# Rotary positions in the causal attention stage: a permutation matmul against a second set of projected weights, and where the even and odd heads are split

## The diff under test

The permutation matmul is gone. The weights hold, beside those of q and k, the same columns with the halves of each head exchanged, so `project` computes each of q and k twice from the convolved input: once for the cosine and once for the sine. VectorE multiplies each bank by its table and, after each sine product, adds it to q or k (`then`). The `project` of a half has 8 tiles of q and k of two matrix products each and 4 of v; before it had 4 of two products, 4 of v and 4 of one product. `qx` and `kx` are made at the start of `maxima`, as the cross attention of the kernel already does it: ScalarE writes the even heads, VectorE the odd ones, each for all 1024 tokens at once, and TensorE, VectorE's reductions and GpSimd's spreading of v follow. The loaded weights grow from 768 KB to 1280 KB and the 64 KB of `swap` are not loaded.

```diff
@@ project
-                if t.needs is not None:
-                    pe.wait_ge(taken[tiles[t.needs].engine].sem, taken[tiles[t.needs].engine].at(count[t.needs]))
...
                 if t.engine == name:
                     eng.wait_ge(summed.sem, summed.at(n + 1))
                     t.take(eng, ps[0:t.rows, n % banks, 0:t.cols]).then_inc(taken[name].sem, 1)
-                elif name == "act":
-                    for copy in t.copies:
-                        eng.wait_ge(taken[t.engine].sem, taken[t.engine].at(count[n]))
-                        copy(eng).then_inc(followed.sem, 1)
+                    if t.then:
+                        eng.wait_ge(taken[name].sem, taken[name].at(count[n]))
+                        t.then(eng).then_inc(followed.sem, 1)
@@ attention
-        if not job.masked:
-            job.qx = k.sb("qx", [P, 2, C, T], ctx=ctx)
-            job.kx = k.sb("kx", [P, 2, C, nk], ctx=ctx)
+        job.qx = k.sb("qx", [P, 2, C, T], ctx=ctx)
+        job.kx = k.sb("kx", [P, 2, C, nk], ctx=ctx)
@@ maxima
         def _(act):
-            for job in to_mask:
+            for job in jobs:
                 act.activation(job.qx[:, 0], job.q, ACT.Copy, scale=k.heads[:, 0:1]).then_inc(masked_act.sem, 1)
                 act.activation(job.kx[:, 0], job.kk, ACT.Identity, scale=k.heads[:, 2:3],
                                bias=k.heads[:, 4:5]).then_inc(masked_act.sem, 1)
...
-                if to_mask and (t, o, groups[0]) == (0, 0, 0):
+                if (t, o, groups[0]) == (0, 0, 0):
                     pe.wait_ge(masked_act.sem, masked_act.at(2 * e + 2))
                     pe.wait_ge(masked_dve.sem, masked_dve.at(2 * e + 2))
...
         def _(dve):
-            for job in to_mask:
+            for job in jobs:
                 dve.tensor_scalar(job.qx[:, 1], job.q, k.heads[:, 1:2], None, ALU.mult).then_inc(masked_dve.sem, 1)
                 dve.tensor_scalar(job.kx[:, 1], job.kk, k.heads[:, 3:4], k.heads[:, 5:6], ALU.mult, ALU.add)\
                    .then_inc(masked_dve.sem, 1)
@@ decoder
-            w = k.sb("w_attn", [P, C, 3 * D], ctx=c1)
-            swap = k.sb("swap", [P, P], ctx=c1)
+            w = k.sb("w_attn", [P, C, 5 * D], ctx=c1)
...
@@ causal_batch
-        crossed = k.sb("crossed_qk", [P, 2, C, W], ctx=c2)
+        turned = k.sb("turned_qk", [P, 2, C, T], ctx=c2)
...
-            for n, dst in enumerate((q, kk)):
+            for n, (dst, table, into) in enumerate(((q, 0, None), (turned[:, 0], 1, q), (kk, 0, None),
+                                                    (turned[:, 1], 1, kk))):
                 for m in range(C):
                     prods = [(w[:, c, n * D + m * P:n * D + (m + 1) * P], hc[:, c, cols]) for c in range(C)]
-                    tiles.append(Tile(prods, "dve", rotate(dst[:, m, cols], crossed[:, n, m, :], cols)))
+                    x, y = dst[:, m, cols], into[:, m, cols] if into else None
+                    tiles.append(Tile(prods, "dve", lambda e, bank, x=x, table=table, cols=cols:
+                                      e.tensor_tensor(x, bank, rope[:, table, cols], ALU.mult),
+                                      then=(lambda e, x=x, y=y: e.tensor_tensor(y, y, x, ALU.add)) if into else None))
             for t in range(4 * h, 4 * h + 4):
-                prods = [(hc[:, c, t * P:(t + 1) * P], w[:, c, 2 * D:3 * D]) for c in range(C)]
+                prods = [(hc[:, c, t * P:(t + 1) * P], w[:, c, 4 * D:5 * D]) for c in range(C)]
                 tiles.append(Tile(prods, "act", copy_to(v[:, t, :]), cols=D))
-            for n, (dst, masked) in enumerate(((q, query), (kk, key))):
-                for m in range(C):
-                    x = dst[:, m, cols]
-                    tiles.append(Tile([(swap[:], crossed[:, n, m, :])], "dve", add_bank(x), needs=first + n * C + m,
-                                      copies=[masked(x, m, cols, par) for par in range(2)]))
@@ lay_out
-    a["ffn_attn"] = rows_first(np.concatenate([wq, wk, wv], axis=1))
-    a["swap"] = np.eye(P, dtype=np.float32)[np.arange(P) ^ half]
+    def turn(w):
+        return w.reshape(D, H, 2, half)[:, :, ::-1, :].reshape(D, D)
+
+    a["ffn_attn"] = rows_first(np.concatenate([wq, turn(wq), wk, turn(wk), wv], axis=1))
...
-    sign = np.where(np.arange(DK) < half, 1.0, -1.0)
+    sign = np.where(np.arange(DK) < half, -1.0, 1.0)
```

More of the change, by code:

```diff
@@ L285, with __init__ @@
 class Tile:
-    def __init__(self, products, engine, take, rows=P, cols=W, copies=(), chunk=None, after=0, needs=None,
+    def __init__(self, products, engine, take, rows=P, cols=W, then=None, chunk=None, after=0, needs=None,
                  completes=None):
         self.products, self.engine, self.take, self.rows, self.cols = products, engine, take, rows, cols
-        self.copies, self.chunk, self.after, self.needs, self.completes = copies, chunk, after, needs, completes
+        self.then, self.chunk, self.after, self.needs, self.completes = then, chunk, after, needs, completes
 def signals_taken(k):
@@ L411, in project @@
     went_by.passed(len(beside))
-    followed.passed(sum(len(t.copies) for t in tiles))
+    followed.passed(sum(1 for t in tiles if t.then))
     for name in taken:
@@ L1048, in __init__ @@
     def __init__(self, q, kk, v, out):
-        self.q, self.kk, self.v, self.out, self.masked = q, kk, v, out, False
+        self.q, self.kk, self.v, self.out = q, kk, v, out
 def attention(k, jobs, nk, causal, recip, lag, wo, ctx):
@@ L1230, in maxima @@
     NJ = len(jobs)
-    to_mask = [job for job in jobs if not job.masked]
     fills = []
@@ L1257, in _ @@
         def _(pool):
-            if to_mask:
-                pool.wait_ge(masked_act.sem, masked_act.at(2 * NJ))
-                pool.wait_ge(masked_dve.sem, masked_dve.at(2 * NJ))
+            pool.wait_ge(masked_act.sem, masked_act.at(2 * NJ))
+            pool.wait_ge(masked_dve.sem, masked_dve.at(2 * NJ))
             for e, job in enumerate(jobs):
@@ L1335, in maxima @@
         c2.pop_all().close()
-    masked_act.passed(2 * len(to_mask))
-    masked_dve.passed(2 * len(to_mask))
+    masked_act.passed(2 * NJ)
+    masked_dve.passed(2 * NJ)
     v_spread.passed(NJ * (H // 4 + 1) + (1 if nk < P else 0))
@@ L1395, in decoder @@
             norm(k, H2, HN, weight=vec[:, :, 0], bias=vec[:, :, 1],
-                 loads=[(w[:], a["ffn_attn"]), (wo[:], a["ffn_proj"]), (rope[:], a["rope"]), (swap[:], a["swap"])])
+                 loads=[(w[:], a["ffn_attn"]), (wo[:], a["ffn_proj"]), (rope[:], a["rope"])])
             qs = [k.sb("q", [P, C, T], ctx=c1) for b in range(B)]
@@ L1401, in decoder, with causal_batch @@
                 with ExitStack() as c2:
-                    pending = causal_batch(k, b, HN, H2, vec, w, wo, swap, rope, qs[b], recip, pending, c2)
+                    pending = causal_batch(k, b, HN, H2, vec, w, wo, rope, qs[b], recip, pending, c2)
             project(k, [], pending=pending)
         experts(k, a, H2, vec)
-def causal_batch(k, b, HN, H2, vec, w, wo, swap, rope, q, recip, pending, ctx):
+def causal_batch(k, b, HN, H2, vec, w, wo, rope, q, recip, pending, ctx):
     kk = k.sb("kk", [P, C, T], ctx=ctx)
     v = k.sb("v", [P, T // P, D], ctx=ctx)
[L1412 to L1415, removed]
     with ExitStack() as c2:
         hc = k.sb("hc", [P, C, T], ctx=c2)
-        crossed = k.sb("crossed_qk", [P, 2, C, W], ctx=c2)
+        turned = k.sb("turned_qk", [P, 2, C, T], ctx=c2)
         ops = []
@@ L1426, in causal_batch @@
         steps(k, "chain", ops)
[L1428 to L1440, removed]
         tiles = []
@@ L1444, in causal_batch @@
             cols = slice(h * W, (h + 1) * W)
-            first = len(tiles)
-            for n, dst in enumerate((q, kk)):
+            for n, (dst, table, into) in enumerate(((q, 0, None), (turned[:, 0], 1, q), (kk, 0, None),
+                                                    (turned[:, 1], 1, kk))):
                 for m in range(C):
                     prods = [(w[:, c, n * D + m * P:n * D + (m + 1) * P], hc[:, c, cols]) for c in range(C)]
-                    tiles.append(Tile(prods, "dve", rotate(dst[:, m, cols], crossed[:, n, m, :], cols)))
+                    x, y = dst[:, m, cols], into[:, m, cols] if into else None
+                    tiles.append(Tile(prods, "dve", lambda e, bank, x=x, table=table, cols=cols:
+                                      e.tensor_tensor(x, bank, rope[:, table, cols], ALU.mult),
+                                      then=(lambda e, x=x, y=y: e.tensor_tensor(y, y, x, ALU.add)) if into else None))
             for t in range(4 * h, 4 * h + 4):
-                prods = [(hc[:, c, t * P:(t + 1) * P], w[:, c, 2 * D:3 * D]) for c in range(C)]
+                prods = [(hc[:, c, t * P:(t + 1) * P], w[:, c, 4 * D:5 * D]) for c in range(C)]
                 tiles.append(Tile(prods, "act", copy_to(v[:, t, :]), cols=D))
-            for n, (dst, masked) in enumerate(((q, query), (kk, key))):
-                for m in range(C):
```

(5 more changed lines are left out.)

## The computation

```python
def _rotate_half(x):
    x1, x2 = (x[..., :x.shape[-1] // 2], x[..., x.shape[-1] // 2:])
    return jnp.concatenate([-x2, x1], axis=-1)

def _attn(x, ln_w, ln_b, conv_w, attn_w, proj_w, n_head):
    B, T, C = x.shape
    D = C // n_head
    h = _layernorm(x, ln_w, ln_b)
    # depthwise causal convolution with 3 taps over the tokens
    h = conv(h, conv_w)
    q, k, v = jnp.split(h @ attn_w, 3, axis=-1)      # each to (B, T, 16, 16)
    cos, sin = _rope_tables(T, D)
    q = q * cos + _rotate_half(q) * sin
    k = k * cos + _rotate_half(k) * sin
    scores = jnp.einsum('bqhd,bkhd->bhqk', q, k) / jnp.sqrt(jnp.float32(D))
    scores = jnp.where(causal, scores, jnp.float32(-1e+30))
    p = jax.nn.softmax(scores, axis=-1)
    y = jnp.einsum('bhqk,bkhd->bqhd', p, v).reshape(B, T, C)
    return y @ proj_w
```

## Baseline

| | |
|---|---|
| median of 3 runs | 2921.41 us (2918.02 to 2925.61) |
| the profiled execution's own time | 2925.61 us |
| its span in the profile | 2923.2 us |
| TensorE busy | 2360.5 us (81%) |
| VectorE busy | 1950.6 us (67%) |
| ScalarE busy | 1807.8 us (62%) |
| GpSimd busy | 1311.9 us (45%) |
| mean granted TensorE clock | 0.925 |

### One profiled run, no edit

How to read it: one execution, slowest core, us unless ns; L and a number is a source line. 1 busy time by engine, 2 the same in 40 slices (tenths; PEclk the granted TensorE clock), 3 DMA queues, 4 the chain that set the end, 5 groups by cost and what they waited for, 6 DMA issues and landing times. The chain is left out here.

```text
span 2923.2 us, 38661 instructions
## 1 busy us (share of the span) xinstructions
PE 2360.5 (81%) x12388; PEld 1192.8 (41%) x12389; DVE 1950.6 (67%) x1758; ACT 1807.8 (62%) x2817; POOL 1311.9 (45%) x492
## 2 busy tenths in 40 slices
PE   5688888888887888888888766787778579969899
PEld 2244444444334444444444323223322345546444
DVE  4699999999768999999994565914841312225520
ACT  4799999999668999999983423064036311113331
POOL 2089998999706999899991111000000210020000
PEclk8899999999998999999998788798889789979999
DMA  2330001000114000100000210010001510020000
GB/s 79 90 80 25 29 25 40 28 26 25 49 53 110 29 25 26 39 29 25 29 15 17 80 68 1 1 35 26 1 20 36 223 35 22 22 82 1 9 1 29
DMA packets 60904, 115.70 MB, mean 40 GB/s; under 512 B 13683, under 2 KB 22003, under 8 KB 59648
## 3 DMA queue, kind: packets, MB, share of 16 engines
q1 hardware_dynamic: 52192, 103.26, 11.0%
q0 software_dynamic: 8608, 11.05, 1.3%
HBM read 86.46 MB, written 27.53 MB: 39 GB/s over the span
## 5 line engine op out<-in xcount | busy, mean ns | idle before, releaser
L926 POOL TENSOR_TENSOR hs<-hs,c_bc 128x2048 f32<-128x2048 f32 x256 | 1166.5, 4557 | 65.0 <-DVE hs L977 50.1
L977 DVE TENSOR_TENSOR_SCAN hs<-decays,carry,ps 128x512 f32<-128x512 f32 x512 | 621.7, 1271 | 10.1 <-PE ps L1004 9.3
L977 DVE TENSOR_TENSOR_SCAN hs<-decays,ps 128x512 f32<-128x512 f32 x512 | 611.0, 1216 | 24.9 <-PE ps L1004 6.7
L1012 PE MATMUL ps<-hs,sel 128*64 128x512 f32 x2048 | 499.8, 609 | 14.5 <-POOL hs L926 14.1
L1004 PE MATMUL ps<-ident,dbu_even 128*128 128x128 f32 x2048 | 295.1, 283 | 93.9 <-DVE hs L977 65.1
L1004 PE MATMUL ps<-ident,dbu_odd 128*128 128x128 f32 x2048 | 294.4, 283 | 91.8 <-DVE hs L977 60.5
L940 ACT ACTIVATE decays<-delta_far,A 128x512 f32<-128x512 f32 x512 | 355.5, 706 | 11.9 <-DVE hs L977 11.8
L940 ACT ACTIVATE decays<-delta_near,A 128x512 f32<-128x512 f32 x512 | 356.0, 706 | 2.0 <-DVE hs L977 1.9
L948 ACT ACTIVATE dbu_odd<-du_turned,b_turned 128x512 f32<-128x512 f32 x512 | 355.6, 706 | 0.0
L948 ACT ACTIVATE dbu_even<-du_turned,b_turned 128x512 f32<-128x512 f32 x496 | 344.4, 706 | 0.0
L1004 PEld LDWEIGHTS ps<-ident,dbu_even 128*128 128x128 f32 x2048 | 219.8, 141 | 244.1 <-DVE hs L977 194.2
(11 more groups left out here) (264 smaller groups left out, 2647.6 us busy)
## 6 DMA issues: line engine op xcount, KB each, us to landing
c_bc<-c_rows SPq DMA_DIRECT2D x256, 128.0 KB, 2.8
o_rows<-osb SPq DMA_DIRECT2D x32, 256.0 KB
u_rows<-u SPq DMA_DIRECT2D x4, 1024.0 KB, 4.5
d_rows<-delta SPq DMA_DIRECT2D x4, 1024.0 KB, 4.2
delta_near<-d_rows SPq DMA_DIRECT2D x4, 1024.0 KB, 9.8
hs<-u_rows SPq DMA_DIRECT2D x4, 1024.0 KB, 6.5
delta_far<-d_rows SPq DMA_DIRECT2D x4, 1024.0 KB, 11.9
w_down<-in_expert_proj SPq DMA_DIRECT2D x1, 4096.0 KB, 36.4
```

Of the source, the lines that this page charges most:

```text
L926: pool.tensor_tensor(x, x, spread(c_bc[:, g, :], 4), ALU.mult).then_inc(weighed.sem, 1)
L977: dve.tensor_tensor_scan(hs[:, quad % RING, n, :], decays[:, s % RING, :], ps[:, DBU + s % RING, :], carry[:, at(i * GB, g), blk] if q els ...
L1012: mm = pe.matmul(ps[lo:lo + DB, ACC + quad % 2 * 2 + j // 2, :], k.sel2[:, :], hs[:, quad % RING, j, :], start=False, stop=False, skip_gro ...
```

## Expected

TensorE was taken to bound `project`, with VectorE and ScalarE following. Added matmuls 13.7, exposed split 4.2 and 1.4, and clock 2 us sum to 21.3 us, so about 2943 us, range 2935 to 2951.

## Timing with the edit

Change in run time: +0.73%.

The kernel after took 2940.84 us (2939.89 to 2942.79, 4 runs) against 2919.74 us (2918.02 to 2925.61, 4 runs) for the kernel before on the same chip: ratio 1.0073, 95% interval 1.0056 to 1.0089. That is 21.1 us slower; the forecast was 2943 us in a range of 2935 to 2951. The profiled execution took 2939.95 us, its span is 2938.1 us.

The account below looks back on a forecast made before the run.

Parts of the forecast that it names:

- the added projection work of TensorE: In project: 16 more projection records less 8 permutation records per half, 3.4 us each half, 13.7 us for four, all on the path.
- The exposed split: Ahead of maxima: making qx and kx there costs 4.2 us in the second sequence, 1.4 us in the first.
- the ScalarE term: At the start of maxima: a ScalarE copy of 2048 elements takes 1.99 us, so qx and kx together about 4.1 us.
- The clock behind the gap: Start of the second sequence's maxima: about 5 us of idling now slows the clock there too, costing about 2 us more.
- the sum of 21.3 us: Whole kernel: matmuls 13.7, split 4.2 and 1.4, clock 2 us, giving about 2943 us, 0.7% slower.
- The strongest way to the other side: Maxima and attention: a shifted clock gives back more than 13 us, about 2928 us; chances 0.05 within 0.3%, 0.02 faster.
- The larger load of weights: In the norm ahead of the stage: the larger load stays inside that norm; no time was added for it.

## Review

### Why the prediction was right, and where its terms were off

**The main cause of the 21 us is the added projection work of TensorE.** The second set of projected weights costs a half of 512 tokens 16 more records of 512 columns and saves 8 records of the permutation. The forecast took 0.43 us for each from the trace before, 3.4 us for a half and 13.7 us for the four halves, all on the path, because TensorE ran without a pause in that stage while VectorE and ScalarE followed it. The price and the path held. The stage's projections grew by 6.5 us in the first sequence and 5.5 us in the second, 12.0 us of the stage's 20.1 (12.3 in a repeat). With one of the two products of each sine tile left out, so that TensorE's work was what it had been, the projections took 6.75 us less in each sequence, 13.5 us together, and the kernel ran at 1.0020 of the time before (1.0008 to 1.0032) instead of 1.0073 (1.0060 in a repeat). That the projections weigh more than the moved split rests on the traces. The timed runs alone do not rank the two: with the split put back into the projections and the added matmuls kept, the kernel ran at 1.0030 (1.0018 to 1.0043), and this interval overlaps the one with the matmuls gone.

**Why 12.0 and not 13.7.** This term of the sum was 1.7 us too large. After the convolution, in which TensorE stands idle for 15.4 us in the first sequence and 12.7 in the second, the first projections run at the lower of the clock's two levels, 1.2 GHz. In the kernel before, the first 16 records took 9.82 and 10.08 us where 16 take 7.03 us at 2.4 GHz, a loss of 2.8 and 3.05 us. In the kernel after, the first 32 took 16.31 and 15.57 us where 32 take 13.90, a loss of 2.4 and 1.7 us. The difference is 1.76 us, which closes the sum. In the first sequence this loss varies from one execution to the next (2.2 to 2.8 us in eight profiles). In the second it goes with the kernel: 1.7 to 1.8 us in the four profiles of kernels that have both the second set of weights and the split in `maxima`, 2.9 to 3.1 us in the four of kernels that lack one of them. Why that is so was not tried. The Trainium skill, page "TensorE: Matmul & The Clock Gate", section "Part 1: The HAM clock gate (the 'warmup' mystery)", says that "the default state is throttled, and activity releases the throttle"; the trace agrees, with a granted clock of 0.54 from 1765 to 1771 us and 1.00 from 1771 to 1777 us in the kernel after.

**The exposed split, forecast 4.2 us in the second sequence and 1.4 us in the first, came out at 4.0 and 0.9 us.** This part of the mechanism held. ScalarE's two operations of 2048 elements took 2.00 and 2.08 us, back to back, and TensorE waited for the second. The forecast read this from the same operation in the cross attention, 1.99 us. VectorE's two (1.29 and 1.34 us) were done 1.4 us before it, and are off the path. The reading that mattered was which copies had been hidden: in the second sequence all of them lay under the four pending output tiles of the first one (a gap of 1.04 us before), while in the first sequence ScalarE's tail already cost a gap of 3.87 us. With the kernel before and only the split moved, the gaps became 5.06 and 5.07 us and the time 8.7 us longer, ratio 1.0032 (1.0020 to 1.0045). For the ScalarE term, the Trainium skill, page "ScalarE: Activation LUTs", section "What ACT_TABLE_LOAD costs", states about 1990 ns for an activation of 2048 elements with one operand that holds a value for each partition; the trace agrees, with 1994 ns for `qx` in the cross attention and 2.00 us here.

**The clock behind the gap, forecast 2 us: the mechanism is shown, its price in the time is not.** In the second sequence the first reduction came 5.23 us after the first score instead of 3.16. With four more matmuls in the gap of the changed kernel it came after 3.16 us, in both sequences, though the scores started no earlier. So the idle time caused the delay. It went with the gap in all eight profiles: 3.16 us where TensorE was idle for at most 1.05 us at a time, 4.84 to 5.23 us where it was idle for 3.87 to 5.07. What is left of it at the end of the stretch is less clear. The second maxima took 1.7 us more after the change (91.88 against 90.16), but four profiles without a long gap there gave 88.70 to 92.45 us and four with one 91.42 to 92.08. The kernel with its gaps filled ran at 1.0048 of the time before (1.0031 to 1.0065), against 1.0073 (1.0056 to 1.0089) and 1.0060 (1.0040 to 1.0080) unfilled, and these intervals overlap.

**What the forecast had not counted.** The first sequence's maxima took 1.05 us more (95.04 against 93.99), and the rest 0.5 us. This is less than one kernel differs from itself: the changed kernel, run again, took 91.42 us for that stretch. Behind a gap of 3.9 to 5.1 us it took 91.4 to 95.0 us in five profiles of four kernels, and 86.9 to 87.9 us in the three in which TensorE was idle there for under 1 us at a time. The kernel before has such a gap too, so the change adds little to it in the first sequence. It also shows why the parts do not simply add: putting the split back into the changed kernel closed the first gap as well, which saves 2.9 us that the kernel before does not, and brought the kernel to 1.0030, 9.5 us over the kernel before, with projections that were 13.7 us longer.

**That the sum of 21.3 us met the 21.1 us of the medians is in part luck.** The term of the matmuls was 1.7 us too large, the 1.6 us of the two stretches not counted are within the scatter, and the changed kernel, run again, was 18.6 us over the kernel before.

**The strongest way to the other side**, a granted clock that gives back over 13 us through the maxima and the attention, did not come: over the whole span the granted clock was 0.925 before and 0.927 after, and the stage behind the projections did not shrink. The larger load of weights stayed inside the norm ahead, as forecast: from the norm's first matmul to the convolution it was 25.7 us before and after.

What stays open is how much of the first gap's clock loss a usual run of the kernel before has. In its one profile, the slowest of its four executions, it was 7 us; with the gap filled, the timed runs gave only 2 us, ratio 0.9994 (0.9984 to 1.0004), not told apart from nothing.

### What to carry to other kernels

Where TensorE works without a pause and the other engines follow it, count each matmul record added to it at its full price. Recomputing a permuted projection took twice the records of permuting the result: here 16 against 8 in a half, at 0.43 us each, 12 of 20 us. Work moved from under another stage to a place between two barriers is paid in full where it was hidden, and only by the difference where it had a tail already; ask this for each pass of the loop by itself. Look at the clock too: here an idle stretch of 3.9 to 5.1 us in front of TensorE work delayed the first reduction behind it by 1.7 to 2.1 us, while what the whole kernel lost by it could not be told from the scatter of its runs.

### What the runs showed of the hardware that was not expected

- Behind an idle stretch of 4.75 us in the changed kernel's first sequence the first 8 score matmuls still ran at full clock (0.50 us) and the next 8 at half (0.81 us), while in its second sequence, behind 5.06 us, the first 8 were slow already (0.81 us). The granted clock was 1.00 in the first gap and 0.95 in the second. In a repeat of the same kernel the first gap was again 4.75 us long, with a granted clock of 0.72, and the first 8 were slow. So the fall can come after work has begun again, and a gap of one length has it sooner or later.
- In the first sequence the difference did not end with the first matmuls. The granted clock over all of the first maxima was 0.88 in the kernel before with the gap filled and 0.79 with it open (one profile each), and the stretch differed by 7 us, of which 2.1 us lay ahead of the first reduction. The timed runs showed only 2 us of it. In the changed kernel with the split put back, the second maxima took 92.45 us with a granted clock of 0.80, though the gap ahead was only 1.05 us. So the later part is not shown to come from the gap.
